# Splitting expert weights in place in three slots, and moving a second shared chunk ahead of the experts

## The chip, the cores and the metric

One core of a Trainium2 chip runs the whole kernel in one launch. The metric is the time of the launch on the device in microseconds (us). The engines are TensorE (PE), VectorE (DVE), ScalarE (ACT), GpSimd (POOL) and SyncE (SP, which only issues DMAs here).

## The reference

Two transformer layers on x of 4 x 1024 tokens by 256 channels, f32. Each block is `x = layernorm(x + block(x))`: a wave attention over heads, an FFN with blockwise 4-bit quantised operands, a window attention, and last a mixture of experts, which is what the change touches:

```python
scores = softmax(xt @ Wr)                       # 4096 tokens, 8 experts
topk_w, topk_idx = top_k(scores, 2); topk_w /= topk_w.sum(-1)
g = silu(einsum('th,ehd->etd', xt, Wg)); u = einsum('th,ehd->etd', xt, Wu)
out_all = einsum('etd,edh->eth', g * u, Wd)     # hidden size 512 per expert
out = sum(out_all[topk_idx, tok] * topk_w)      # of the two experts chosen
shared = silu(x @ Sg) * (x @ Su) @ Sd           # a ninth expert, for all tokens
return out + shared
```

## The kernel before, in words

Matrix products are made in three passes (`three`, L1604 to L1606): each f32 operand is split into a high part in the PE's rounded f32 format and a low part, the rest, and hi*hi, hi*lo and lo*hi are summed. So each operand needs an ACT copy (the high part) and a DVE or POOL subtraction (the low part).

The code is one list of instructions per engine; its order is written by hand and engines meet at semaphores. After the window attention (a loop over 8 chunks of 512 tokens, `step` and `step_chunk`) the last block runs in these stages.

*Shared weights.* SP loads the shared expert (`experts[E]`, 1.5 MB) into `raw[:, 1]` and expert 0 into `raw[:, 0]`. Inside the attention, ahead of its last three steps, ACT copies `SWh` (L623) and DVE subtracts `SWl` (L1378). POOL has the deviations of the norm.

*Logits.* PE transposes each chunk (`rows_transposed`), ACT copies it to `rx`, two buffers (`rows_copied`, L592), PE multiplies it by the router's weights (`logits`). SP stores each finished chunk of X to DRAM (`tokens`, `x_kept`); after them it loads expert 1.

*Routing.* DVE finds the two best experts of all tokens by some fifteen small operations (L1402 to L1437), PE sums one-hot rows over tokens (L1915, L1916, semaphore `d_pre`), DVE computes places in a list by expert (L1441 to L1489: `pos`, `of_tile`, `in_tile`, `in_row`), ACT scales `in_tile` (L642, 32 operations), PE multiplies the two (`token_table`, L1924), and DVE copies the result to `token_of` (L1493): for each of 71 tiles of 128 places the tokens in it. PE does the first two gate_up groups of shared chunk 0 in between (it waits for `d_cnt` and the table), and the rest of that chunk behind the table.

*A shared chunk* (`shared(c, h)` on PE, ACT and DVE): for j = 0 to 3 PE multiplies gate and up (12 matmuls of 512 columns), ACT takes silu (`gs`, L658), DVE the product (`hb`, L1521), ACT its high part (`Hh`, L664), DVE its low part (`Hl`, L1525). Then PE transposes the next chunk of X (`x_transpose`, L1909, 8 matmuls), ACT and DVE split it (`DTh`, `DTl`, L633 and L1386), and PE multiplies down (48 matmuls of 256 columns), which DVE adds to X. In all 48 + 8 + 48 matmuls. Expert 0 is split by ACT (L645) and DVE (L1497).

*Rows by expert.* POOL reads tokens by index, a tile per indirect DMA (`fetch`, L879), into one of six stages, and stores groups of up to four tiles to `tokens_by_expert` (`keep`, L886, semaphore `d_rows`). ACT's queue loads `xe` from there, three tiles ahead. POOL's list: tiles 0 to 7, load expert 2, split expert 1, load expert 3, groups 2 to 7, then for each further expert: wait until the one two before it is done (`cum_tiles`, `e_dn`), split (two operations, L874 and L876), load the one two ahead into `raw`, and for e = 2 and 3 the next eight and the last two groups of reads.

*Expert tiles.* 71 tiles; tile i of expert e multiplies gate and up with `EWs` at `e % 2 * SLOT` (a high and a low copy of the expert's weights), ACT silu (L676), DVE product (L1549), PE transposes it (L1978), ACT and DVE split it (L681, L1553), PE multiplies down, DVE copies to `ye` (L1561), SP stores it to `expert_outputs`. Tiles 0 to 2 and the last four are written out, the rest is a loop of pairs.

*The end.* Shared chunks 1 to 7 run behind the tiles. POOL meanwhile gathers the two expert rows of each token (`gather`, L922, 8 indirect DMAs a chunk, 64 in all, ahead of any deviation), DVE adds them times the gate (`gated`, L1505, between its products), takes statistics, POOL the deviation (`deviation4`), ACT normalises, SP stores y.

## Time and profile before

| | us |
|---|---|
| median of 3 runs | 1294.0 (1293.58 to 1297.88) |
| the profiled execution | 1290.87, span 1289.1 |
| PE busy | 1062.1 (82%), 6040 matmuls |
| DVE busy | 798.8 (62%) |
| ACT busy | 471.4 (37%) |
| POOL busy | 452.2 (35%) |

All times of the trace are microseconds from the start of the span. A group of rows gives the line of the kernel, the engine, the operation and output<-inputs. "Idle before" names what ended an idle time; "issue" means that the profile shows nothing the engine waited for. The granted clock is a share of the full 2.4 GHz of PE; its lower level is 1.2 GHz. PE's matmuls are pipelined, so one that is listed at 0.39 us starts 0.23 us behind the one before it at the upper level.

### The profile page before, as it was taken

The page shows a single profiled execution, that of the slowest core. Times are in us where ns is not written, and L with a number is a line of the kernel's source. Part 1 is how long each engine was busy: PE and PEld are TensorE (multiplying, and loading weights), DVE is VectorE, ACT ScalarE, POOL GpSimd, SP SyncE. Part 2 cuts the span into 40 slices and gives each one's busy share as a digit, 9 for nine tenths or more (in the row PEclk, how much of TensorE's full clock was granted, in tenths as well). Part 3 has the DMA queues.
Part 4 walks back from the last instruction along what each step waited for, and adds up shares of the span by engine and source line. Part 5 has one row for each costly group of instructions (what it writes and reads, how often), then busy time and mean ns, then how long its engine had stood idle before and what let it go on. Part 6 is the DMA issues. An engine that isn't in the chain of part 4 may idle for free.

```text
span 1289.1 us, 19492 instructions
## 1 busy us (share of the span) xinstructions
PE 1062.1 (82%) x6040; PEld 926.6 (72%) x6041; DVE 798.8 (62%) x1345; ACT 471.4 (37%) x820; POOL 452.2 (35%) x385
## 2 busy tenths in 40 slices
PE   5599843699999999989377885899999999316996
PEld 4477633699999989979355774788888887215886
DVE  7978898899999877874842331334444443104787
ACT  6636433244444445655241220222323222001345
POOL 3202022245554462311058277743044002771011
PEclk9999976899999999989678896999999998657999
DMA  6100100000000003102035346431211111330002
GB/s 256 50 17 1 74 0 29 1 1 1 0 0 0 1 1 119 34 33 99 0 115 193 117 147 193 150 128 57 98 57 49 55 51 53 104 105 25 1 17 115
DMA packets 40053, 82.05 MB, mean 64 GB/s; under 512 B 5826, under 2 KB 28100, under 8 KB 38596
## 3 DMA queue, kind: packets, MB, share of 16 engines
q0 software_dynamic: 9840, 36.19, 8.9%
q1 hardware_dynamic: 19652, 35.53, 7.4%
q10 hardware_dynamic: 10512, 9.70, 2.5%
q8 instruction: 29, 0.48, 0.2%
q14 instruction: 20, 0.16, 0.0%
HBM read 54.65 MB, written 26.74 MB: 63 GB/s over the span
## 4 chain that ended last, share of the span: by engine, by line
PE 48%; issue 17%; DVE 14%; DVEq 9%; POOL 5%; ACT 3%; another core or an unknown queue 2%; POOLq 1%; DMA 1%; ACTq 0%
PE PS L1604 13%; PE PS L1606 12%; PE PS L1605 12%; POOL gathered L922 5%; PE PS L1978 3%; PE PS L1728 2%; DVEq L1135 2%; DVEq L1240 2%; PE PS L1633 1%; DVEq L1252 1%; DVEq L1148 1%; DVE hx L1147 1%; PE PS L1962 1%; PE PS L1889 1%
## 5 line engine op out<-in xcount | busy, mean ns | idle before, releaser
L1549 DVE TENSOR_TENSOR hb<-PS,gs 128x512 f32<-128x512 f32 x71 | 49.1, 692 | 174.3 <-ACT gs L676 142.2
L1604 PE MATMUL PS<-EWs,xeh 128*128 x284 | 124.1, 437 | 1.6 <-DVE xel L1543 1.6
L1605 PE MATMUL PS<-EWs,xeh 128*128 x284 | 115.1, 405 | 0.0
L1606 PE MATMUL PS<-EWs,xel 128*128 x284 | 114.7, 404 | 0.0
L676 ACT ACTIVATE gs<-PS 128x512 f32<-128x512 f32 x71 | 42.5, 598 | 180.6 <-PE PS L1606 147.9
L1604 PE MATMUL PS<-EWs,heh 128*128 x284 | 87.8, 309 | 20.4 <-issue 17.4
L1604 PE MATMUL PS<-WGh,bxh 128*128 128x352 f32 x256 | 87.2, 340 | 20.6 <-DVE hv L1234 14.3
L922 POOL DMA_INDIRECT gathered<-expert_outputs,pos x64 | 60.7, 949 | 116.6 <-DMA expert_outputs<-ye 97.4
L1728 PE MATMUL PS<-WD,htf 128*128 128x256 f32 x384 | 88.5, 380 | 1.6 <-ACT htf L483 1.5
L681 ACT ACTIVATE heh<-PS 128x512 fp32r<-128x512 f32 x71 | 42.5, 598 | 122.9 <-PE PS L1978 85.2
L874 POOL TENSOR_TENSOR EWs<-raw,zrow 128x3072 fp32r<-128x3072 f32 x7 | 47.6, 6806 | 108.4 <-PE PS L1606 108.4
L1605 PE MATMUL PS<-WGl,bxh 128*128 128x352 f32 x256 | 84.3, 329 | 0.0
L1606 PE MATMUL PS<-WGh,bxl 128*128 128x352 f32 x256 | 84.3, 329 | 0.0
L1553 DVE TENSOR_TENSOR hel<-PS,heh 128x512 fp32r<-128x512 f32 x71 | 49.1, 692 | 56.1 <-ACT heh L681 46.3
L1606 PE MATMUL PS<-EWs,hel 128*128 x284 | 81.6, 287 | 0.0
L1605 PE MATMUL PS<-EWs,heh 128*128 x284 | 81.5, 287 | 0.0
L1728 PEld LDWEIGHTS PS<-WD,htf 128*128 128x128 f32 x384 | 71.2, 190 | 10.9 <-ACT htf L483 2.5
L1604 PEld LDWEIGHTS PS<-EWs,heh 128*128 128x128 f32 x284 | 55.1, 194 | 21.6 <-issue 21.6
L1604 PE MATMUL PS<-xh,WQh 128*128 128x512 f32 x128 | 52.8, 413 | 20.5 <-DVE WQl L970 13.2
L1604 PEld LDWEIGHTS PS<-EWs,xeh 128*128 128x128 f32 x284 | 56.1, 198 | 16.4 <-issue 3.1
L1604 PEld LDWEIGHTS PS<-WGh,bxh 128*128 128x128 f32 x256 | 49.6, 194 | 24.3 <-issue 15.5
L1606 PEld LDWEIGHTS PS<-EWs,xel 128*128 128x128 f32 x284 | 55.8, 196 | 11.5
(345 smaller groups left out, 3097.3 us busy)
## 6 DMA issues: line engine op xcount, KB each, us to landing
raw<-experts POOLq DMA_DIRECT2D x6, 1536.0 KB
expert_outputs<-ye SPq DMA_DIRECT2D x71, 128.0 KB
xe<-tokens_by_expert ACTq DMA_DIRECT2D x69, 128.0 KB
raw<-experts SPq DMA_DIRECT2D x3, 1536.0 KB, 7.1
xraw<-xT SPq DMA_DIRECT2D x8, 512.0 KB, 4.9
X<-x SPq DMA_DIRECT2D x1, 4096.0 KB, 16.8
tokens<-X SPq DMA_DIRECT2D x8, 512.0 KB, 3.1
y<-X SPq DMA_DIRECT2D x8, 512.0 KB, 2.6
```

The lines of the kernel that those rows point to most:

```text
L676: act.activation(gs[:, h], PS[:, 2], ACT.Silu).then_inc(e_si, 1)
L681: act.activation(heh[:, h].rearrange("p a c -> p (a c)"), PS[:, 4 + h], ACT.Copy).then_inc(e_hhi, 1)
L874: pool.tensor_tensor(hi, src, zrow[:, :].unsqueeze(1).to_broadcast([P, EW // D, D]), ALU.add)
L922: pool.indirect_dma_start(out=gathered[c][:, j, t], out_offset=None, in_=YS, in_offset=bass.IndirectOffsetOnAxis(ap=pos[:, j, 4 * c + t:4 ...
L1135: dve.drain()
L1549: dve.tensor_tensor(hb[:, h], PS[:, 3], gs[:, h], ALU.mult).then_inc(e_hb, 1)
L1553: dve.tensor_tensor(hel[:, h].rearrange("p a c -> p (a c)"), PS[:, 4 + h], heh[:, h].rearrange("p a c -> p (a c)").bitcast(F32), ALU.subtr ...
L1604: pe.matmul(out_, wh, vh, start=first, stop=False)
L1605: pe.matmul(out_, wh, vl, start=False, stop=False)
L1606: return pe.matmul(out_, wl, vh, start=False, stop=last_)
L1728: mm = pe.matmul(PS[:, 7, i * D:(i + 1) * D], htf[:, i, k], WD[:, k], start=k == 0, stop=k == FT - 1)
L1978: t = pe.transpose(PS[:, 4 + h, j * P:(j + 1) * P], hb[:, h, j * P:(j + 1) * P], ident)
```

## The change

1. `EWs` gets three slots (`SLOTS`); expert e lies in slot (e + 2) % 3. The raw weights of an expert are loaded onto the low half of its slot (`raw_of`), and the low part is written over them. `raw` is gone; `shared_raw` lies on `SWl` in the same way. DVE computes `slot_of_tile` by five small operations, and PE loads it as a register beside the expert's number. POOL splits expert 0 too, right behind the window attention; a load of e waits until expert e - 3 is done.
2. `rx` has six buffers. Chunks 0 and 1 of it feed `DTh` and `DTl` directly; chunks 2 to 7 are stored by SP to `tokens_transposed` (`XTD`), and ACT's queue loads one at a time back into `late_rows`. PE's `x_transpose` is gone. As `Hh`, `gs`, `hb` lie on `rx`, ACT waits for all six stores (`xt_kept`) before the first shared silu.
3. Two shared chunks (`AHEAD`) are computed before the tiles, beside the routing. For their first six j (`ON_POOL`) ACT copies up to `ups` and POOL makes `hb` and `Hl` (`early`); the last two j stay on DVE, behind `token_of`. `SWl` moves behind the attention. PE's list there: gate_up(0, 0..2), places, gate_up(0, 3), down 0, gate_up(1, 0..3), token_table, down 1.
4. POOL's list of reads, loads and splits is in another order; at the end it gathers seven chunks, makes the first deviation, gathers the eighth. DVE's `gated` parts start a chunk later and so lie denser. `deviation4` uses a semaphore in place of drains.

The diff, cut to its core:

```diff
+SLOTS = 3
+AHEAD = 2
+ON_POOL = 6
+RX = 6
...
-            sp.dma_start(raw[:, 0], experts[0]).then_inc(d_raws[0], 16)
+            sp.dma_start(raw_of[2][:], experts[0]).then_inc(d_raw, 16)
...
+            with sp.Fori(0, NCH - 1) as c:
+                rows_kept(c)
+            transposed_kept(2)
+            transposed_kept(3)
+            rows_kept(NCH - 1)
             sp.wait_ge(d_shi, 1)
-            sp.wait_ge(d_slo, 1)
-            sp.dma_start(raw[:, 1], experts[1]).then_inc(d_raw, 16)
+            sp.wait_ge(d_lg, 1)
+            sp.dma_start(raw_of[0][:], experts[1]).then_inc(d_raw, 16)
+            for c in range(4, NCH):
+                transposed_kept(c)
...
@@ ACT @@
+            for n in range(AHEAD):
+                x_high(n, n, rx[:, n])
             for c in range(5, NCH):
                 rows_copied(c)
...
+            def early(c, j):
+                n = 4 * c + j
+                act.wait_ge(d_gu, n + 1)
+                wait(act, p_hb, n - 1)
+                act.activation(gs[:, j % 2], PS[:, 2 + 2 * (j % 2)], ACT.Silu)
+                act.activation(ups[:, j % 2], PS[:, 3 + 2 * (j % 2)], ACT.Copy).then_inc(d_si, 1)
+                act.wait_ge(p_hb, n + 1)
+                hidden_high(c, j)
+            act.wait_ge(xt_kept, 16 * (NCH - AHEAD))
+            for n in range(ON_POOL):
+                early(n // 4, n % 4)
             act.wait_ge(d_tile, 1)
...
-            act.activation(EWs[:, 0:EW], raw[:, 0], ACT.Copy).then_inc(d_shi, 1)
...
@@ POOL @@
+            pool.wait_ge(d_raw, 32)
+            split_expert(0)
+            for n in range(ON_POOL):
+                j = n % 4
+                pool.wait_ge(d_si, n + 1)
+                pool.tensor_tensor(hb[:, j % 2], gs[:, j % 2], ups[:, j % 2], ALU.mult).then_inc(p_hb, 1)
+                pool.wait_ge(d_hhi, n + 1)
+                pool.tensor_tensor(Hl[:, j], hb[:, j % 2], Hh[:, j].bitcast(F32), ALU.subtract).then_inc(p_hlo, 1)
...
             def load_expert(e):
-                pool.wait_ge(w_ready, e - 1)
-                pool.dma_start(raw[:, e % 2], experts[e]).then_inc(d_raws[e % 2 + 1], 16)
+                if e >= SLOTS:
+                    used = pool.value_load(cum_tiles[0:1, e - SLOTS:e - SLOTS + 1], min_val=1, max_val=NE)
+                    pool.wait_ge(e_dn, used)
+                    pool.tensor_tensor(freed[:], zrow[:, 0:4], zrow[:, 0:4], ALU.add)
+                pool.dma_start(raw_of[(e + 2) % SLOTS][:], experts[e]).then_inc(d_raw2, 16)
...
             load_expert(2)
             split_expert(1)
-            load_expert(3)
-            pool.wait_ge(d_dn, 2)
-            gather_tokens(2, 8)
-            for e in range(2, E):
-                split_expert(e)
-                if e + 2 < E:
-                    load_expert(e + 2)
-                if e < 4:
-                    gather_tokens(8 * (e - 1), min(8 * e, len(GROUPS)))
+            pool.wait_ge(d_dn, 2 * AHEAD)
+            gather_tokens(2, 4)
+            loaded(2)
+            gather_tokens(4, 9)
+            load_expert(3)
+            gather_tokens(9, 13)
+            loaded(3)
+            gather_tokens(13, 17)
+            load_expert(4)
+            loaded(4)
+            gather_tokens(17, len(GROUPS))
+            for e in range(5, E):
+                load_expert(e)
+                loaded(e)
...
-            for c in range(NCH):
+            for c in range(NCH - 1):
                 gather(c)
+            deviation4(0, 0, 2)
+            gather(NCH - 1)
...
@@ DVE @@
-            dve.wait_ge(d_shi, 1)
-            dve.tensor_tensor(SWl[:], raw[:, 1], SWh[:].bitcast(F32), ALU.subtract).then_inc(d_slo, 1)
             for c in range(NCH - 2, NCH + 1):
                 step(c, c % 2)
...
+            for n in range(AHEAD):
+                x_low(n, n, rx[:, n])
+            dve.wait_ge(d_shi, 1)
+            dve.tensor_tensor(SWl[:], shared_raw[:], SWh[:].bitcast(F32), ALU.subtract).then_inc(d_slo, 1)
             dve.drain()
             dve.wait_ge(d_lg, NCH)
...
@@ PE @@
+            pe.wait_ge(d_slo, 1)
+            pe.wait_ge(d_xlo, 1)
+            for j in range(3):
+                gate_up(0, j)
+            places()
+            gate_up(0, 3)
+            down_s(0)
+            pe.wait_ge(d_xlo, 2)
+            for j in range(4):
+                gate_up(1, j)
+            token_table()
+            down_s(1)
             x_transpose_e(0, 0)
             tile(0, 0, first=True)
+            pe.wait_ge(d_add, 2 * AHEAD)
```

## Rows read from the trace of the kernel before

**Rows 1.** The page, part 4: the chain that ended last, by engine
```profile
PE 48%; issue 17%; DVE 14%; DVEq 9%; POOL 5%; ACT 3%; another core or an unknown queue 2%; POOLq 1%; DMA 1%; ACTq 0%
```

**Rows 2.** Windows: stretch, length, busy (count) by engine, granted clock, DMA share, GB/s
```profile
613.24:649.48 36.24, 13.66 (x98) 10.77 (x96) 30.93 (x64) 14.31 (x36) 0.00 (x0) 0.66 0.00 0
669.49:1084.07 414.58, 373.36 (x2129) 322.39 (x2129) 151.36 (x283) 104.60 (x212) 169.21 (x98) 0.93 0.33 106
1084.07:1172.40 88.33, 28.46 (x107) 22.09 (x108) 6.76 (x9) 5.94 (x9) 60.75 (x64) 0.60 0.33 97
1172.40:1289.10 116.70, 106.41 (x613) 92.68 (x613) 88.08 (x197) 48.49 (x83) 9.94 (x20) 0.95 0.09 37
```

**Rows 3.** Timeline, DVE and PE in the attention loop: start, us, operation, [idle <-releaser]
```profile
567.30 3.36 DVE L1378 TENSOR_TENSOR SWl<-raw,SWh 128x3072 fp32r<-128x3072 f32 x1 [3.39 <-ACT SWh L623]
...
572.38 0.77 PE L1604 MATMUL PS<-XTh,QKh 128*128 128x512 f32 x1 [5.11 <-DVE X L1315]
```

**Rows 4.** Timeline, POOL, DVE and ACT around the routing
```profile
598.43 0.20 POOL L838 TENSOR_TENSOR cnm<-cnm,crs 128x4 f32<-128x4 f32 x1
...
613.24 0.42 DVE L1402 TENSOR_REDUCE rt<-PS 128x32 f32<-128x256 f32 x1 [16.31 <-PE PS L1889]
...
623.05 1.22 DVE L1386 TENSOR_TENSOR DTl<-PS,DTh 128x1024 fp32r<-128x1024 f32 x1
...
637.78 9.82 ACT L642 ACTIVATE in_tile<-in_tile,C 128x142 f16<-128x142 f16 x32 [20.95 <-DVE in_tile L1482]
...
648.31 0.23 DVE L1493 TENSOR_SCALAR token_of<-PS 128x71 int32<-128x71 f32 x1 [1.30 <-PE PS L1924]
...
673.98 0.60 ACT L676 ACTIVATE gs<-PS 128x512 f32<-128x512 f32 x1 [5.27 <-PE PS L1606]
```

**Rows 5.** DVE and POOL side by side; then min/median/max and mean of POOL operations
```profile
185.97 1.76 DVE L1149 SCALAR_TENSOR_TENSOR wq<-wq,wq 128x1536 f32<-128x1536 bf16 x1
...
187.81 4.25 POOL L762 TENSOR_TENSOR wrow<-wq,wsc 128x1536 f32<-128x1536 f32 x1 [15.52 <-DVE wq L1149]
...
189.47 4.20 DVE L1149 SCALAR_TENSOR_TENSOR wq<-wq,wq 128x1536 f32<-128x1536 bf16 x1
...
L762 POOL TENSOR_TENSOR bq<-bx,qsc x16: 1058/1062/2375, 197.6 to 423.1; 128x512 f32<-128x512 f32 x16
...
L874 POOL TENSOR_TENSOR EWs<-raw,zrow 128x3072 fp32r<-128x3072 f32 x7 | 47.6, 6806 | 108.4 <-PE PS L1606 108.4
```

**Rows 6.** Windows, expert tiles from one silu to another, undisturbed
```profile
863.78:1077.69 213.91, 213.91 (x1292) 187.33 (x1291) 91.73 (x172) 63.25 (x129) 41.45 (x7) 1.00 0.20 64
```

**Rows 7.** Windows, POOL's indirect reads of tokens alone (count), then clock and DMA
```profile
683.90:724.92 41.02, 22.32 (x24) 0.75 0.66 215
759.87:807.63 47.76, 29.86 (x32) 0.75 0.66 217
827.49:843.86 16.37, 6.46 (x7) 0.79 0.78 238
```

**Rows 8.** Gathers (group), PE beside them and at a chunk's end, windows of chunks
```profile
L922 POOL DMA_INDIRECT gathered<-expert_outputs,pos x64 | 60.7, 949 | 116.6 <-DMA expert_outputs<-ye 97.4
...
1097.40 1.04 PE L1909 MATMUL PS<-C,X 128*128 128x128 f32 x8
...
1132.50 0.37 PE L1604 MATMUL PS<-SWh,Hh 128*128 128x256 f32 x1 [2.43 <-issue]
...
1230.23:1247.64 17.41, 17.41 (x105) 15.48 (x104) 15.06 (x37) 5.83 (x9) 3.06 (x5) 1.00 0.00 1
...
1265.05:1289.10 24.05, 13.76 (x84) 12.16 (x82) 16.64 (x42) 15.72 (x30) 3.12 (x8) 0.88 0.33 132
```

**Rows 9.** The page, part 6: DMA issues, KB each, us to landing
```profile
raw<-experts SPq DMA_DIRECT2D x3, 1536.0 KB, 7.1
xraw<-xT SPq DMA_DIRECT2D x8, 512.0 KB, 4.9
tokens<-X SPq DMA_DIRECT2D x8, 512.0 KB, 3.1
```

More of the change, by code:

```diff
@@ L185, in build @@
         place["at"] = kept + TOP
-        rx = sb("rx", [P, 2, KD, CH])
+        rx = sb("rx", [P, RX, KD, CH])
+        place["at"] = kept + TOP + 8 * 1024
         cw = sb("cw", [P, 3, KD, D])
@@ L232, in build @@
         slot_at = place["at"]
-        EWs = sb("EWs", [P, 2 * SLOT], F32R)
+        EWs = sb("EWs", [P, SLOTS * SLOT], F32R)
+        raw_of = [nc.alloc_sbuf_tensor_at(f"raw_of{n}", [P, EW], F32, offset=base + slot_at + 4 * (n * SLOT + EW)) for n in range(SLOTS)]
+        hi_of, lo_of = ([EWs[:, n * SLOT + i * EW:n * SLOT + (i + 1) * EW] for n in range(SLOTS)] for i in range(2))
+        place["at"] = slot_at - 8 * 1024 - 16 * 1024 - 4 * 1024
+        late_rows = sb("late_rows", [P, KD, CH])
         place["at"] = slot_at
@@ L652, in normalise, with shared @@
                     last_.then_inc(d_ln, 1)
-            def shared(c, h, after=True, chunks=()):
-                for j in range(4):
-                    act.wait_ge(d_gu, 4 * c + j + 1)
-                    wait(act, d_hb, 4 * c + j - 1)
-                    act.activation(gs[:, j % 2], PS[:, 2 + 2 * (j % 2)], ACT.Silu).then_inc(d_si, 1)
-                    if chunks:
-                        normalise(chunks[j // 2], 2 * (j % 2), 2 * (j % 2) + 2)
-                    act.wait_ge(d_hb, 4 * c + j + 1)
-                    if j == 0:
-                        wait(act, d_dn, 2 * c)
-                    act.activation(Hh[:, j], hb[:, j % 2], ACT.Copy).then_inc(d_hhi, 1)
-                if after:
-                    x_high(c + 1, 1 - h, 0)
+            def shared(c, js=range(4), chunks=((), (), (), ())):
+                for j in js:
+                    n = 4 * c + j
+                    act.wait_ge(d_gu, n + 1)
+                    act.wait_ge(p_hb, min(n - 1, ON_POOL))
+                    wait(act, d_hb, n - 1 - ON_POOL)
+                    act.activation(gs[:, j % 2], PS[:, 2 + 2 * (j % 2)], ACT.Silu).then_inc(d_si, 1)
+                    for piece in chunks[j]:
+                        normalise(*piece)
+                    act.wait_ge(d_hb, n + 1 - ON_POOL)
+                    hidden_high(c, j)
+                    if j == 1 and AHEAD <= c < NCH - 1:
+                        act.wait_ge(d_xlo, c + 1)
+                        load_rows(c + 1)
+                if AHEAD <= c < NCH - 1:
+                    x_high_late(c + 1)
             def x_high_e(i, h):
@@ L694, in tile @@
                         rows(i + 3, 1 - h)
-            shared(0, 0)
+            shared(1, range(2, 4))
             x_high_e(0, 0)
@@ L1570, in tile @@
                     y_out(i - 1, 1 - h)
-            shared(0, 0)
+            dve.wait_ge(p_hlo, ON_POOL)
+            shared(1, range(2, 4))
             x_low_e(0, 0)
+            added(1)
             tile(0, 0, first=True)
@@ L2017, in _ @@
             h_transpose_e(NE - 1, 0)
-            down_e(NE - 1, 0, expert_of(NE - 1) % 2 * SLOT)
+            down_e(NE - 1, 0, slot_of(NE - 1))
             pe.wait_ge(e_y, NE)
-            for c in range(1, NCH):
-                shared(c, c % 2, c < NCH - 1)
+            for c in range(AHEAD, NCH):
+                pe.wait_ge(d_xlo, c + 1)
+                for j in range(4):
+                    gate_up(c, j)
+                down_s(c)
 OUT_SHAPE = (P, NT, D)
```

258 lines of the change are left out of this document (136 added, 122 removed).

## The prediction, made before the change was run

> **What bounds the kernel now.** I read the page first, and there the chain that ended last [rows 1]. TensorE (PE) leads the chain with 48%, but "issue" has 17%: time in which the engine waited for nothing that the profile shows. "Issue" lies in the second half for the most part, so I cut that into stages with the windows view [rows 2]. From 613.24 to 649.48 PE is busy for 13.66 of 36 us: VectorE (DVE) works out the routing alone. From 669.49 to 1084.07 run 71 expert tiles. From 1084.07 to 1172.40 PE is busy for 28.46 of 88.33 us at a granted clock of 0.60 (a mix of its two levels, 1.2 and 2.4 GHz), while GpSimd (POOL) issues 64 gathers. After that PE is the bound: five shared chunks at 17.41 us each with PE busy throughout [rows 8], then the end of the last.
>
> **Expert tiles.** Undisturbed, 43 tiles take 213.91 us, 4.975 each, PE busy all the time (129 activations, three a tile) [rows 6]. There are three stretches in which POOL issues the indirect reads of tokens (24, 32 and 7 of them). In these four, four and two tiles took 41.02, 47.76 and 16.37 us [rows 7]; at 4.975 a tile, 21.1, 27.9 and 6.4 us are lost, 55.4 for 63 reads: 0.88 us a read, hardly dependent on the length of the stretch. Weights are never what a tile waits for there. Such stretches take from all engines, with "issue" as the reason.
>
> **The gathers at the end.** 64 gathers, 1.25 us apart (0.95 busy and 0.30 idle) [rows 8]. PE does its first 16 us or so of work at speed, then one matmul each 2.8 us, of which 2.43 are "issue" [rows 8]. In the 88.33 us it starts 107 matmuls [rows 2], two more than a shared chunk has (105 by the windows of a chunk [rows 8]).
>
> The Trainium skill (Runtime: NRT & Kernel Launch, Instruction fetch mechanics) says that an engine streams its own code and that the cost is mostly hidden. If that held here, nothing in this stretch would depend on the gathers and only the chunk that is moved could be won: 17.4 us at the end in place of the 24 below, a total near 1276. The row of 2.43 us does not agree with hidden cost if code it is; no row names the cause, so I go by the loss per gather.
>
> **The change, part by part** (times in the clock of the trace of before).
>
> 1. *SWl leaves the attention loop.* DVE waits 3.39 us for SWh and then takes 3.36 us for SWl, and behind that PE waits 5.11 us for X [rows 3]. SWh stays where it is on ScalarE (ACT). Without SWl and its wait DVE can take the last residual rows when their matmuls end, near 567.3 instead of 570.6 to 572.2: 3.9 us earlier. PE then no longer falls to the lower clock: the matmul at 572.38 took 0.77 us. Value 5 us, bounds 3.5 and 6. SWl itself goes ahead of the logits, where DVE is idle for 16.31 us [rows 4].
>
> 2. *GpSimd's split of expert 0 takes that cover.* It is two operations of 6.81 us [rows 5], from 598.6 (behind the last deviation [rows 4]) to 612.5. A DVE operation that reads SBUF beside it is held: "wq" at 189.47 took 4.20 us beside a POOL operation that ended at 192.06, and 1.76 us at 185.97, alone [rows 5]. The two x_low (1.22 us each [rows 4]) and SWl (3.36) therefore run after 612.5 and end near 618.3. ACT's copies of chunks 6 and 7 into rx wait for the x_low, so the last logits come near 618 too, instead of 613.24: +5.1 us. If DVE were not held: +0.8 (two x_high of 1 us before the copy of chunk 5).
>
> The Trainium skill (SBUF — State Buffer, Who interferes with whom) says that a DVE operation with two SBUF inputs and a GpSimd one that reads SBUF block each other for a whole instruction. The trace agrees with 4.20 against 1.76 us. It is the rule that speaks most against this change, since both x_low, SWl, most of the routing and GpSimd's products are of these kinds.
>
> 3. *Six stores of transposed rows, and ACT's wait for all of them.* ACT's first silu now waits for xt_kept. On SP's queue stand tokens for chunk 7, experts[1] and four stores of 512 KB, 4 MB from 604.7 on. A store of 512 KB lands in 3.1 us and 1.5 MB in 7.1 [rows 9], so about 15 us in line: 619.5. PE meets it with gate_up(0,0) and (0,1), up to 623.8, so this wait costs little. Bounds 0 and 5.
>
> 4. *Routing beside two shared chunks.* PE's places() now stands behind gate_up(0,2), which waits for the silu of n=0 near 622: the copy of tot, which stood behind the x_low at 623.05, goes from 624.2 to 629.2. From there 13.6 us of DVE work lead to in_tile [rows 4]. Beside it lie POOL's 12 products, 1.06 us each by its operation of that shape [rows 5], or 1.2, in a chain of 3.4 us per n with ACT (silu 0.60 [rows 4], copy and Hh of the same shape, product 1.2, rest hand-over), from 622 to about 646. Each can hold DVE once: between 0 and 14.4 us; I take 7, as half of the DVE operations have one SBUF input or read PSUM. in_tile is ready near 650. ACT's 32 operations on it (9.82 us) follow; they also stand behind the six early(n), which end near 648. DVE's in_row takes its 9.2 us and is followed by the slot arithmetic (1.3) and added(0) (1.3). So token_of comes at 661 to 662 instead of 648.31: +13.5.
>
> 5. *What that delays.* ACT may not start the first tile's silu before the first rows are kept in DRAM, 15.1 us behind token_of. Before, the silu at 673.98 [rows 4] came 25.7 us behind token_of, since the whole of shared(0) down lay between. Now down_s(1) (5.7 us of matmuls) ends by about 669, so the silu is at 677: +3 us, with two chunks done instead of one. Expert 0's split on ACT and DVE (2.75 and 3.35 us) is gone from this path, in the cover of that wait. Bounds: no hold at all, token_of at 654.6, silu at 669: -5; every product held and the silu chain late: +8. Value +3.
>
> 6. *Three places for weights, x_transpose gone.* In the experts no tile waited for weights, so a third place wins nothing there. The 63 reads of tokens inside the loop stay, now in pieces of 8, 20, 16, 16 and 3 between splits: at 0.88 us each the loss stays 55. PE has one more load of a register per tile, behind matmuls that fill 4.975 us: 0 to 7 us, value 1. x_high_late and x_low_late beside tiles 68 and 69: 1. Together +2. Rows for tile 5 are kept near 699, about when it runs: cover, but thin.
>
> 7. *The end.* One chunk fewer, and 56 gathers ahead of the first deviation instead of 64: 8 x 1.25 = 10.0 us less of the slow stretch. PE at its end has done chunk 2 and a few matmuls, as before chunk 1 and two. So the five chunks and the rest behind 1172.40 become four and the rest: -17.41. The eight transposes per chunk (0.8 us net, a group of 1.04 [rows 8]) go: PE's chunk is 16.6, three times 0.8 won = -2.4. But the gated sums are pushed together: DVE has 15.06 us of work in its fullest chunk [rows 8], and shared(6) gets two parts more (0.8 each), so it takes about 17.7: +0.3. The last gets a part and one set of statistics more: +2.5 on the 24.05 of the last stretch. The eight gathers of chunk 7 come later, beside a running chunk: at 0.88 to 1.1 us each up to 9, but PE kept its speed for some 15 us of the first stretch, so 3. Sum: -10.0 -17.4 -2.4 +0.3 +2.5 +3 = -24; bounds -29 and -17. late_rows is issued at j=1 and wanted 5.5 us later, against 4.9 for a load of that size [rows 9]: it just fits.
>
> **Sum.** -5 +3 +2 -24 = -24 us on a span of 1289.1, whose run took 1290.87; the median of the three runs is 3.1 above that. Taken off the median of 1294.0: 1270, and since parts 4 and 6 were both taken from their dear side, I set 1268.
>
> **The rivals.**
> - *No hold between DVE and GpSimd.* Parts 2 and 4 then give 0.8 instead of 5.1 and the first silu is 5 us early: 1268 - 8 = 1260. Against it: the 4.20 us row. For it: in the stretch from 637.78 ACT, not DVE, sets the pace. 15%.
> - *The moved chunk is all that is won.* Gather(7) costs PE its full 9 us, or the slow stretch ends by something other than the count of gathers: 1268 + 8 = 1276. For it: in the loop even 7 reads cost 6.4 us. 15%.
> - *Slower: the loss belongs to the stretch, not the read.* The reads now come in five pieces instead of three. At 18.5 us a piece (55.4 / 3) they cost 92 instead of 55: +37, so 1305. It decides from a fixed cost of 13 us a piece. Against it: the 7 reads cost 6.4 us. 7%.
> - *The front delays the experts by its full bound* (+8, and late rows for tile 5, +5): 1278. 8%.
> - The forecast itself: 50%. The 5% that are left: 3 for no change, by several of the bounds at once, one each for a further cause on either side.
>
> The range reaches from 1249 (forecast with part 7 at -29, part 5 at -5 and some of the loop's loss) to 1285 (the forecast with part 7 at -17 and the front's bound). A measurement of this kernel can tell 0.3%, 4 us, from no change. From the cases: faster 0.50 + 0.15 + 0.15 + 0.08 and the one further, with one given to "same", 0.88; same 0.04; slower 0.08.
>
> **What would show it.** Right: PE's wait for X at 572 shrinks to about 1 us; x_low and SWl in the trace last far longer than 1.2 and 3.4 us or start after POOL's split; token_of comes later relative to the logits (48 us instead of 35 behind 613.24, less the shift); the expert stage keeps some 415 us; from its end to the end of the span 181 us instead of 205, with one matmul each 2.8 us until 6 us behind the 56th gather. Wrong: waits of PE for EWs or xe in the expert stage, a stage that differs by more than 10 us, a silu that waits for xt_kept by more than 5 us, or a chunk at the end that is longer than 17.4 us.

## The result, and the profile of the changed kernel

The kernel got slower: 1304.1 us (median of 10 executions) against 1294.2 us (10 of the kernel before), a ratio of 1.0075 with a 95% interval of 1.0056 to 1.0095. The forecast was 1268, range 1249 to 1285. The profiled execution has a span of 1301.3 us, 12.2 more than before; the medians differ by 9.9, and 3.7 of the 12.2 are no work of the change (the attention loop starts that much later in this execution, see below).

To see where the 12.2 us come from I cut both traces at ACT's silus (the first and the last of the 71 tiles, the first of the late shared chunks) and at the logits' reduce. The windows of both kernels, columns as in [rows 2] (the engines in the order PE, PEld, DVE, ACT, POOL; PEld is PE's loading of weights). Before:

```profile
613.24:673.98 60.74, 32.74 (x194) 26.86 (x192) 42.49 (x77) 21.07 (x46) 17.00 (x12) 0.72 0.17 59
673.98:1077.69 403.71, 364.58 (x2090) 315.33 (x2089) 149.13 (x279) 103.41 (x210) 164.72 (x98) 0.94 0.33 105
1077.69:1089.41 11.72, 9.62 (x41) 7.77 (x40) 2.23 (x4) 1.20 (x3) 2.79 (x3) 0.71 0.13 41
1089.41:1289.10 199.69, 129.53 (x708) 110.55 (x706) 94.84 (x206) 54.42 (x92) 67.90 (x82) 0.81 0.19 63
```

After:

```profile
615.36:675.49 60.13, 51.95 (x274) 40.28 (x273) 46.28 (x77) 24.02 (x58) 26.58 (x21) 0.83 0.08 23
675.49:1118.31 442.82, 373.36 (x2088) 314.17 (x2089) 150.46 (x280) 104.11 (x212) 173.64 (x105) 0.95 0.32 102
1118.31:1127.11 8.80, 6.78 (x41) 5.66 (x40) 2.23 (x4) 1.20 (x3) 1.00 (x1) 1.00 0.10 32
1127.11:1301.30 174.19, 110.55 (x564) 90.42 (x562) 86.68 (x195) 48.80 (x83) 70.77 (x83) 0.79 0.27 88
```

Up to the first tile's silu +1.5, the tiles +39.1, between them and the shared chunks -2.9, the end -25.5: together +12.2. The end did what was forecast (-24). The stage for which I had forecast +2 took 39 more.

Its PE work is the same (2088 and 2090 matmuls), and the granted clock is no lower. What is new is on the page in the group of the first matmul of each tile's gate and up. Before:

```profile
L1604 PE MATMUL PS<-EWs,xeh 128*128 x284 | 124.1, 437 | 1.6 <-DVE xel L1543 1.6
```

After, and the chain by engine that answers to [rows 1]:

```profile
PE 46%; DVE 14%; issue 10%; DVEq 9%; POOL 9%; another core or an unknown queue 5%; ACT 3%; POOLq 2%; DMA 2%; ACTq 0%
...
L1685 PE MATMUL PS<-EWs,xeh 128*128 x284 | 122.8, 432 | 36.1 <-issue 34.4
...
L1685 PEld LDWEIGHTS PS<-EWs,xeh 128*128 128x128 f32 x284 | 55.4, 195 | 62.4 <-issue 52.8
```

34 us idle in front of one line, put down to "issue": no engine, no semaphore and no DMA is named. "Issue" as a share of the chain has even fallen (17 to 10%), because the end has less of it; a share over the whole span hides a cost that is new in one stage. The timeline shows the place. Before:

```profile
1014.43 0.66 PE L1978 MATMUL PS<-C,hb 128*128 128x128 f32 x4
1014.91 0.50 PE L1604 MATMUL PS<-EWs,xeh 128*128 x1
```

After:

```profile
1047.29 0.66 PE L2050 MATMUL PS<-C,hb 128*128 128x128 f32 x4
1048.43 0.50 PE L1685 MATMUL PS<-EWs,xeh 128*128 x1 [0.48 <-issue]
```

From the transposes of hb to the first matmul of the next tile it is 1.14 us instead of 0.48. What the change adds between them in `tile` is only `at = slot_of(i)`, a load of a register; the waits for semaphores there were there before. The transposes wait for hb: in the trace of before DVE has it ready at 1014.37 and they start at 1014.43. The tiles beside which POOL does not read come every 5.665 us (median from silu to silu) instead of 4.98: 0.69 x 70 = 48 us. Beside the reads of tokens 46.3 us are lost instead of 55.1 (the stage less 70 medians), which gives 9 back: 39. In the last four tiles, which are written out so that the index is a constant, the extra is smaller: 5.37 us a tile instead of 4.96. So a part of the 0.69 us comes with an index that is a register of the loop; how, is not shown.

The front, by the timelines of DVE, POOL and ACT of the changed kernel, for [rows 3] and [rows 4]:

```profile
567.54 1.65 DVE L1380 SCALAR_TENSOR_TENSOR X<-PS,sinv,X 128x256 f32<-128x256 f32 x4
...
590.91 1.41 DVE L1403 BATCH_NORM_STATS2 st<-X 128x6 f32<-128x256 f32 x4
...
601.89 8.85 DVE L1449 TENSOR_TENSOR DTl<-rx,DTh 128x1024 fp32r<-128x1024 f32 x2 [8.36 <-ACT DTh L650]
610.66 3.35 DVE L1467 TENSOR_TENSOR SWl<-shared_raw,SWh 128x3072 fp32r<-128x3072 f32 x1
615.36 0.42 DVE L1472 TENSOR_REDUCE rt<-PS 128x32 f32<-128x256 f32 x1 [1.36 <-PE PS L1970]
...
661.03 0.23 DVE L1580 TENSOR_SCALAR token_of<-PS 128x71 int32<-128x71 f32 x1 [0.51 <-PE PS L1997]
...
595.18 6.71 POOL L914 TENSOR_TENSOR EWs<-raw_of,zrow 128x3072 fp32r<-128x3072 f32 x1
602.04 7.62 POOL L916 TENSOR_TENSOR EWs<-raw_of,EWs 128x3072 fp32r<-128x3072 f32 x1
...
610.83 1.02 ACT L615 ACTIVATE rx<-PS 128x1024 f32<-128x1024 f32 x1 [6.21 <-DVE DTl L1449]
...
618.45 0.60 ACT L677 ACTIVATE gs<-PS 128x512 f32<-128x512 f32 x1 [0.41 <-PE PS L1687]
...
675.49 0.60 ACT L721 ACTIVATE gs<-PS 128x512 f32<-128x512 f32 x1 [5.66 <-DMA tokens_by_expert<-even_rows]
```

The first x_low is held until POOL's split ends (609.66) and the second follows at once, ACT's copy waits for them, and the first silu of the experts waits for the rows in DRAM: as forecast, link by link. To size the front one needs a common point, for a statistics operation of the attention loop starts at 542.43 in the trace of before and at 546.14 in this one, and in the twelve traces of the experiments anywhere from 542.58 to 546.95, whichever kernel it is. From that operation to the last BATCH_NORM_STATS2 of the attention (594.68 before) it is 52.25 us before and 44.77 after; in two further traces of the old front it is 52.75 and 52.73, and in the ten further traces with SWl behind the attention 44.7 to 44.8. From there to the first tile's silu it is 79.30 before and 84.58 after. Five experiments leave this front as it is, and there it comes to 84.61 to 85.46, so a difference below 1 us in it means nothing.

### The profile page after: what moved, and what is told of

The parts are those of the page before. It is cut to its first block, busy times and chain, and to the rows that moved or that the text cites. A ratio compares the mean times of both kernels' runs of the same rounds, so it can differ in the third digit from the quotient of the medians.

```text
span 1301.3 us, 19649 instructions
## 1 busy us (share of the span) xinstructions
PE 1072.4 (82%) x5976; PEld 920.4 (71%) x5977; DVE 805.7 (62%) x1337; ACT 471.7 (36%) x825; POOL 485.2 (37%) x404
## 4 chain that ended last, share of the span: by engine, by line
PE 46%; DVE 14%; issue 10%; DVEq 9%; POOL 9%; another core or an unknown queue 5%; ACT 3%; POOLq 2%; DMA 2%; ACTq 0%
PE PS L1685 13%; PE PS L1687 11%; PE PS L1686 11%; PE PS L1809 2%; DVEq L1200 2%; PE PS L2050 2%; POOL Hh L929 2%; DVEq L1305 2%; POOL even_rows L929 2%; POOLq L915 2%; POOL EWs L916 1%; PE PS L1714 1%; POOL Hl L929 1%; DVEq L1213 1%
## 5 line engine op out<-in xcount | busy, mean ns | idle before, releaser
L1685 PE MATMUL PS<-WGh,bxh 128*128 128x352 f32 x256 | 88.3, 345 | 20.1 <-DVE hv L1299 13.6
L1685 PEld LDWEIGHTS PS<-EWs,xeh 128*128 128x128 f32 x284 | 55.4, 195 | 62.4 <-issue 52.8
L1685 PEld LDWEIGHTS PS<-EWs,heh 128*128 128x128 f32 x284 | 55.1, 194 | 18.8 <-issue 18.8
L1685 PE MATMUL PS<-DTh,SWh 128*128 128x512 f32 x128 | 53.9, 421 | 16.1 <-issue 12.9
L914 POOL TENSOR_TENSOR EWs<-raw_of,zrow 128x3072 fp32r<-128x3072 f32 x8 | 54.3, 6785 | 28.1 <-DMA raw_of<-experts 28.1
```

Of the source, the lines that this page charges most:

```text
L914: pool.tensor_tensor(hi, raw, zrow[:, :].unsqueeze(1).to_broadcast([P, EW // D, D]), ALU.add)
L1685: pe.matmul(out_, wh, vh, start=first, stop=False)
```

## Experiments

Ratios are against runs of the kernel before on the same chip. Two theories stood at the start: PLACE, that the load is exposed because it stands behind the transposes that wait for hb; and NUMBER, that a third load costs wherever it stands.

**1. The old kernel with its own load in that place.** Two loads, as before, one of them moved.

```diff
-                e = expert_of(i)
                 if not first:
                     h_transpose_e(i - 1, 1 - h)
+                e = expert_of(i)
```

> The kernel before, with one edit: PE reads the expert's number of a tile behind the four transposes of hb instead of ahead of them. Still two register loads a tile. Place theory (a load behind the transposes is exposed, 0.66 us a tile in the trace of after): 5.63 us a tile instead of 4.975, about +40 to +46 us on 1294. Number theory (it is the third load that costs, wherever it stands): no change, 1294.

Measured: 1331.2 us, ratio 1.0348 (1.0327 to 1.0370), a tile each 5.71 us, stage 441.4. The waits of PE between 880 and 1070, away from POOL's reads (waits in total, times, longest):

```profile
PE PS L1604 <- issue: 18.3, 33, 0.6
```

In the same stretch the changed kernel has

```profile
PE PS L1685 <- issue: 16.8, 33, 0.6
```

One line moved by two lines costs the old kernel more than the whole change. The place alone suffices. Here too the last four tiles take less, 5.43 us instead of 4.97, while those of the loop take 0.73 more.

**2. The old kernel with a third load, ahead of the transposes.**

```diff
                 e = expert_of(i)
+                expert_of(i)
```

> The kernel before, with a third register load a tile, a second reading of the expert's number ahead of the transposes. Place theory: covered by the matmuls that are queued, 4.98 us a tile, 1294 within 3. Number theory: some 40 us more.

Measured: 1301.2 us, ratio 1.0115 (1.0089 to 1.0142), a tile each 5.335 us (0.36 more), the wait now in front of the transposes:

```profile
PE PS L1978 <- issue: 6.7, 18, 0.4
```

Neither theory holds alone. PLACE expected nothing, NUMBER 40 us, and it was 15. The trace has 8 of it in the stage: 0.36 x 70 = 25 less 16.5 that the loss beside the reads fell; of the 12.2 us by which its span is longer, 3.5 are a later start of the attention. Every second tile has a gap of 0.40 and takes some 5.5 us, the others take 5.1 and show no gap. One load ahead of the transposes is covered, a second not wholly.

**3. The changed kernel with its third load ahead of the transposes.**

```diff
                 e = expert_of(i)
+                at = slot_of(i)
                 if not first:
                     h_transpose_e(i - 1, 1 - h)
-                at = slot_of(i)
```

> The changed kernel, with the load of slot_of_tile moved ahead of the transposes of hb. Place theory: 4.98 us a tile again, 1304 - 44 = 1260 (the rest of the change then gives about -34 against before, as the stages outside the tiles and the shorter loss beside the reads suggest). Number theory: 1304, unchanged.

Measured: 1273.4 us, ratio 0.9882 (0.9851 to 0.9914), a tile each 5.26, stage 418.1. It is the second experiment from the other side: 0.28 us a tile remain. The move alone turns a change that loses 0.75% into one that wins 1.2%.

**4. The changed kernel without the added loads.** The place of the weights is worked out from the expert's number, which is in a register anyway.

```diff
-                at = slot_of(i)
+                at = (e + 2) % SLOTS * SLOT
...
-                    before = slot_of(i - 1)
+                    before = (expert_of(i - 1) + 2) % SLOTS * SLOT
```

> The changed kernel, with the place in EWs computed by register arithmetic from the expert's number, (e + 2) % 3, and no load of slot_of_tile: two loads a tile, none behind the transposes. Both theories: 4.98 us a tile, about 1260. If the arithmetic with a remainder of three costs PE's sequencer time behind the transposes, some tenths of a us a tile more, 10 to 20 us above a_early.

Measured: 1261.6 us, ratio 0.9825 (0.9792 to 0.9858), a tile each 4.975. Windows:

```profile
672.79:1075.91 403.12, 363.05 (x2088) 316.05 (x2089) 149.81 (x280) 104.06 (x211) 173.82 (x105) 0.94 0.35 112
1075.91:1084.79 8.88, 6.79 (x41) 5.67 (x40) 2.23 (x4) 1.20 (x2) 0.82 (x1) 1.00 0.09 31
1084.79:1259.20 174.41, 110.36 (x564) 90.54 (x562) 86.63 (x195) 48.81 (x83) 70.77 (x84) 0.79 0.27 88
...
1197.00:1213.60 16.60, 16.60 (x98) 14.70 (x97) 14.50 (x31) 5.81 (x10) 9.05 (x10) 1.00 0.31 96
```

The stage is back at 403.1 (before 403.7) and the whole wins 1.75% of 1286.3 us: 22.5 us of the 24 forecast. So the added load is the only step that failed by much. It also settles the rival on the reads: they now stand in five pieces, and the stage loses 54.9 us beside them, before 55.1 in three; a fixed cost of 18.5 us a stretch would have made it 92. But the 54.9 are not all a price of reads: two tiles (10.27 and 8.39 us from silu to silu) lose 8.7 of them, and there ACT waits 8.90 us for rows to land in DRAM. The last row is a shared chunk beside which POOL issues the eight gathers of chunk 7 (1198.4 to 1208.4): PE is busy for all of its 16.60 us. Eight gathers cost a running chunk nothing, where I had put 3.

That row raised a question with more in it than the first. The 56 gathers ahead of it cost some 60 us and these eight none: is it their number or the length of the row? The other experiments are built on this kernel. Each group ran on its own chip, whose kernel before had a median of 1286.3 us for experiments 1 to 4, 1296.1 for 5 to 7, 1293.3 for 8 to 10 and 1288.1 for 11 and 12, so ratios of different groups can't be compared to better than some tenths of a per cent.

**5. Gathers in six pieces.** Each piece waits until PE begins the next chunk.

```diff
-            for c in range(NCH - 1):
-                gather(c)
-            deviation4(0, 0, 2)
-            gather(NCH - 1)
+            k = 0
+            for n, some in enumerate((10, 11, 11, 11, 11, 10)):
+                if n:
+                    pool.wait_ge(d_dn, 2 * (AHEAD + n))
+                for _ in range(some):
+                    gather(k)
+                    k += 1
+                if n == 3:
+                    deviation4(0, 0, 2)
```

> Built on the kernel with its places by register arithmetic (span 1259.2, 0.9825 of before). POOL's 64 gathers of expert rows are no longer issued in a row of 56 and a row of 8, but as 10, 11, 11, 11, 11 and 10, each piece let go when PE begins the next of the six shared chunks 2 to 7; the deviation of chunks 0 and 1 follows the fourth piece. All else is as it was. Theory RUN (the forecast's reading: a loss sets in only after some 15 us of reads in a row, and a short piece costs a chunk nothing, as the 8 gathers of 1198 to 1209 did): a piece takes 12.5 to 14 us of a chunk's 16.6, so all six chunks keep 16.6 to 17, PE's clock stays at its upper level, and the time from the first late silu to the end is 6 x 16.7 + 12 = 112 to 120 us in place of 174.4: near 1203 us, ratio about 0.94. Theory COUNT (each gather costs PE 0.9 us wherever it stands once the first have gone): the chunks come to about 16.6 + 10 = 26 us each, the sum to the end stays 165 to 175, ratio 0.98.

Measured: 1224.1 us, ratio 0.9445 (0.9406 to 0.9484). The window from the first late silu to the end:

```profile
1086.83:1221.30 134.47, 105.32 (x564) 91.02 (x562) 87.47 (x195) 48.76 (x83) 72.12 (x84) 0.92 0.35 114
```

and the waits there, of PE behind 1084 and of DVE behind 1100 (total, times, longest):

```profile
PE PS L1689 <- DVE Hl L1613: 8.2, 6, 2.9
...
DVE hb L1609 <- issue: 14.4, 9, 3.6
```

134.5 us instead of 174.4 with the same number of gathers, so the number is not the cause. But the chunks took 17.9, 19.2, 20.6, 20.8 and 21.3 us, not 16.7. PE now waits for DVE, which has the gaps of "issue" itself.

**6. Is POOL what holds the x_low?** Expert 0's split goes to ACT and DVE.

```diff
-            split_expert(0)
...
+                if n == 2:
+                    act.activation(hi_of[2], raw_of[2][:], ACT.Copy).then_inc(d_ehi, 1)
...
+            dve.wait_ge(d_ehi, 1)
+            dve.tensor_tensor(lo_of[2], raw_of[2][:], hi_of[2].bitcast(F32), ALU.subtract).then_inc(w_ready, 1)
```

> Built on the same kernel. GpSimd's split of expert 0 (6.7 and 7.6 us, 591.6 to 606.1) is given to ACT (the high part, behind the third early silu) and DVE (the low part, behind the hidden products of chunk 1, ahead of the first tile's x_low), 2.8 and 3.4 us. Theory HOLD (DVE's two x_low took 7.7 us together only because POOL read SBUF beside them): each x_low takes 1.2 us again, SWl ends near 605, the logits end 4 to 5 us earlier, and the first tile's silu comes near 668 to 669 instead of 672.8: ratio about 0.979 of before, 4 us less than the kernel it is built on. Rival: the hold is not POOL's doing (the x_low waits for the copies out of PSUM, or ACT's chain sets the pace later anyway): x_low stays long or the first silu stays at 672 to 673, and the low part on DVE costs up to 3 us.

Measured, by the timelines of DVE and ACT:

```profile
601.79 2.36 DVE L1451 TENSOR_TENSOR DTl<-rx,DTh 128x1024 fp32r<-128x1024 f32 x2 [8.38 <-ACT DTh L651]
...
610.21 0.43 DVE L1474 TENSOR_REDUCE rt<-PS 128x32 f32<-128x256 f32 x1 [2.78 <-PE PS L1974]
...
615.91 0.60 ACT L678 ACTIVATE gs<-PS 128x512 f32<-128x512 f32 x1 [3.02 <-DMA tokens_transposed<-rx]
...
673.96 0.60 ACT L724 ACTIVATE gs<-PS 128x512 f32<-128x512 f32 x1 [8.86 <-DMA tokens_by_expert<-even_rows]
```

The hold is POOL's: both x_low take 2.36 us instead of 8.85, and from the last BATCH_NORM_STATS2 (590.81) to the logits' reduce it is 19.4 us, after 24.45 in the changed kernel. The Trainium skill (SBUF — State Buffer, Who interferes with whom) states such a block between a DVE operation with two inputs in SBUF and a GpSimd one that reads SBUF; these rows agree. But of the 5 us only 1.4 to 2.3 reach the first tile (83.15 us behind that operation, after 84.58 to 85.46): the first early silu waits 3.02 for a store that was covered before, then PE, then the rows. Ratio 0.9758 (0.9702 to 0.9813), which can't be told from experiment 4.

**7. Four products on GpSimd instead of six.**

```diff
-ON_POOL = 6
+ON_POOL = 4
...
-            for j in range(4):
+            for j in range(2):
                 gate_up(1, j)
             token_table()
+            for j in range(2, 4):
+                gate_up(1, j)
             down_s(1)
```

> Built on the same kernel. GpSimd makes the hidden products of four n instead of six; the other two (chunk 1's first) join the two that ACT and DVE make behind token_of, and PE's token table stands ahead of them. In the kernel it is built on ACT reaches in_tile only at 648.1, 6 us behind DVE's in_tile (642.0), because the fifth and sixth early silus wait 5.9 us for PE and 2.8 to 3.8 us for POOL. Theory CHAIN (ACT's early chain sets token_of): in_tile's scaling starts at 642, token_of comes near 652 to 654 instead of 658.3, and the first tile's silu 4 to 6 us earlier, near 668: ratio about 0.979. Rival: what is taken from ahead of token_of comes back behind it (two more silu chains of 1.4 to 3.4 us, then down_s of 5.7 us, ahead of the first tile): the first silu stays at 671 to 674.

Measured: ratio 0.9725 (0.9685 to 0.9765). ACT waits for in_tile now, no longer the other way round (timelines of ACT and DVE):

```profile
645.20 9.82 ACT L687 ACTIVATE in_tile<-in_tile,C 128x142 f16<-128x142 f16 x32 [8.00 <-DVE in_tile L1551]
...
656.78 0.22 DVE L1580 TENSOR_SCALAR token_of<-PS 128x71 int32<-128x71 f32 x1
```

token_of comes 65.4 us behind the last BATCH_NORM_STATS2 (591.34), after 71.0 in experiment 4 (658.34 less 587.36), yet the first tile's silu wins only 1.6 (83.8 after 85.4; 0.8 against the earliest of the same front). The rival, that it comes back behind token_of, is the better half of it.

**8. The reads of tokens in the expert stage paced too**, on experiment 5: four reads each four tiles, let go 12 tiles ahead.

```diff
                 for g in range(first, end):
+                    if g >= 4:
+                        pool.wait_ge(e_dn, 4 * g - 12)
...
-            gather_tokens(4, 9)
+            gather_tokens(4, 6)
             load_expert(3)
-            gather_tokens(9, 13)
+            gather_tokens(6, 7)
             loaded(3)
```

(and so on, one or two groups between the loads and splits of the later experts)

> Built on the kernel with paced gathers at the end (span 1221.3, 0.9445 of before). In the expert stage the reads of tokens are paced too: the group of four reads for tiles 4g to 4g+3 is let go when 4g - 12 tiles are done, so that from tile 4 on four reads (5 us) fall in each 20 us, with the splits of the experts between them. The waits are constants that suit this input's even routing; with very uneven routing this order could hang, so it is an experiment and not a kernel to keep. Now the stage loses 52.8 us beside 63 reads (404.5 less 70 tiles of 5.025). Theory RUN (the loss needs reads in a row for longer than about 15 us): only the first 14 or so reads can still cost, the stage comes to 360 to 370 us and the kernel to 0.91 to 0.92 of before. Theory COUNT (in the loop each read costs 0.88 us wherever it stands, since there even seven cost 6.4): the stage stays at 400 to 405 and the ratio at 0.944. At the end the six pieces showed 1.3 to 4.7 us lost by eleven gathers, 0.1 to 0.4 each; by that size the stage would be 365 to 380.

Measured: 1195.6 us, ratio 0.9245 (0.9203 to 0.9286). Windows of the tiles and of the end:

```profile
673.41:1041.81 368.40, 352.39 (x2089) 306.87 (x2089) 149.99 (x280) 103.78 (x212) 174.17 (x105) 0.99 0.39 123
1050.69:1188.10 137.41, 107.18 (x564) 92.04 (x562) 87.43 (x195) 48.78 (x83) 74.06 (x84) 0.90 0.35 111
```

The stage loses 17.7 us (368.4 less 70 x 5.01) instead of 52.8. My 0.88 us a read was a mean over reads that stood in stretches of 7, 24 and 32; it is no price of a read. And half of what is left has another cause. Two tiles, 11.06 and 8.23 us from silu to silu, lose 9.3 of the 17.7, and between them stands

```profile
704.36 0.60 ACT L726 ACTIVATE heh<-PS 128x512 fp32r<-128x512 f32 x1 [9.69 <-DMA tokens_by_expert<-Hh]
```

ACT, in its own order, waits there for the rows of tiles 8 to 11 to be kept in DRAM, and PE then waits 6.91 us for hel. POOL reads these rows only from 690.68 on, behind its split of expert 1, and stores them at 700.53, behind four reads more. This is the cover of part 6 of the forecast ("thin"), and it did not hold; the wait is 7.2 us or more in six of the experiments (1.82 in the changed kernel). No experiment moved these reads ahead of the split.

**9. Pieces of 13, 13, 12, 10, 9, 7** in experiment 5.

> Built on the kernel with paced gathers at the end. The pieces are 13, 13, 12, 10, 9 and 7 in place of 10, 11, 11, 11, 11 and 10. There the chunks came to 17.9, 19.2, 20.6, 20.8 and 21.3 us: PE waited for Hl, and DVE had gaps of issue, more so in the late chunks, where DVE has the gated sums as well. Theory DVE (what a gather costs now is time of DVE and ACT, so it is cheap while DVE has slack): the early chunks rise by about 0.5 us each, the late ones fall by 1 to 2, and the end comes 2 to 3 us earlier by the shorter last piece: ratio about 0.94. Rival RUN LENGTH (beyond 15 us in a row PE crawls again): 13 gathers take 16.2 us, nearly a whole chunk, so the first chunks go to 20 or more and the kernel is slower than with even pieces, 0.95.

Measured: ratio 0.9467 (0.9439 to 0.9494), chunks 24.5, 22.5, 23.1, 20.1 and 18.1 (this profiled execution, 1233.2 us, is the slowest of its five; their median is 1225.4). The rival was right for the long pieces, which cost far more than the 0.5 us of the theory, the theory for the late, short ones, and in sum nothing is won. Windows of 4 us around the first piece (PE busy, its count, granted clock), whose gathers start at 1088.35:

```profile
1096.00:1100.00 4.00, 4.00 (x21) 1.00 0.71 230
1100.00:1104.00 4.00, 3.18 (x28) 1.00 0.35 99
1104.00:1108.00 4.00, 1.77 (x8) 1.00 0.22 66
1108.00:1112.00 4.00, 3.11 (x13) 0.53 0.00 0
1112.00:1116.00 4.00, 4.00 (x13) 0.62 0.24 70
```

PE has full work for 12 us of gathers; in the next 8 us it is busy for 4.95, and after that it runs at a granted clock of 0.53, then 0.62, mostly at 1.2 GHz. The first five chunks take 108.5 us, with even pieces 99.9.

**10. All of it together:** experiments 4, 6, 7, 8 and 9.

> All together: places by arithmetic, GpSimd's products for four n, expert 0 split on ACT and DVE, reads paced in the loop, gathers in pieces of 13, 13, 12, 10, 9 and 7. At the front the two changes alone showed x_low back at 2.4 us for both (4.8 us earlier logits), and ACT no longer late for in_tile; each alone ended in another wait (ACT for PE, rows kept by POOL). If they add up, token_of comes near 652 and the first tile's silu at 667 to 670 in place of 673. The rest as in the two other kernels of this group: near 0.905 of before by theory RUN, 0.935 by COUNT.

Measured: 1184.5 us, ratio 0.9163 (0.9126 to 0.9200). The first tile's silu comes 81.5 us behind the last BATCH_NORM_STATS2 (85.4 in experiment 4), in the next two kernels 80.4 and 80.3. At token_of the two edits of the front simply add up: it comes 61.8 us behind that operation, with one of them alone at 66.7 and 65.4, with neither at 70.1 to 71.0. At the first tile they give 3 to 5 us together, and 1.4 to 2.3 and 0.8 to 1.7 alone; that each was the other's next wait is not shown by that.

**11. The same with even pieces**, and **12. in pieces of two and three**, let go behind each gate and up group:

```diff
+            for c in range(AHEAD, NCH):
+                for at, some in enumerate((2, 2, 2, 2, 3) if c < NCH - 1 else (2, 2, 2, 2, 1)):
+                    if at:
+                        pool.wait_ge(d_gu, 4 * c + at)
+                    elif c > AHEAD:
+                        pool.wait_ge(d_dn, 2 * c)
```

> The kernel with all changes together (0.9163, span 1180.7), with the gathers at the end in the even pieces of 10, 11, 11, 11, 11 and 10 again. With 13, 13, 12 its first chunks took 18.2, 23.9 and 23.6 us. If run length is what costs (PE had gaps of issue from 13 us behind the first gather of a piece, and then its clock fell), the first chunks come to 18 to 20 us, the late ones to 21, and the end is 3 to 5 us shorter: ratio about 0.913. If the loss is by the number of gathers and the state of DVE alone, the sum of the chunks stays and the ratio is 0.916.

> As the kernel beside it, but the same eleven gathers per chunk are let go in fives: two when the chunk begins, two behind each of the first three gate and up groups, three behind the fourth (in the last chunk one), so none stands more than three in a row (3.8 us). Theory RUN (the loss grows with the length of a row of gathers): nothing is lost but what DVE and ACT are held for a single gather, all chunks at 16.7 to 18 us, the end 10 us shorter than with even pieces, ratio about 0.905. Theory COUNT or DVE (each gather takes time of DVE and ACT wherever it stands, and late chunks have none to spare): the chunks stay at 18 to 21 us and the ratio within 0.3% of the kernel beside it.

Measured: 1176.0 us, ratio 0.9129 (0.9095 to 0.9164), and 1167.7 us, ratio 0.9068 (0.9036 to 0.9101). Windows of the latter, chunk by chunk:

```profile
1047.09:1063.80 16.71, 16.71 (x97) 14.77 (x96) 8.14 (x11) 5.89 (x10) 10.41 (x11) 1.00 0.37 114
1063.80:1080.90 17.10, 16.87 (x98) 14.86 (x97) 13.83 (x29) 5.93 (x10) 10.50 (x11) 1.00 0.37 115
1080.90:1098.00 17.10, 17.01 (x98) 14.86 (x97) 14.59 (x31) 5.91 (x10) 10.49 (x11) 1.00 0.39 119
1098.00:1114.70 16.70, 16.70 (x98) 14.79 (x97) 14.54 (x31) 5.91 (x10) 12.77 (x14) 1.00 0.35 109
1114.70:1131.60 16.90, 16.81 (x97) 14.73 (x96) 15.49 (x35) 7.60 (x13) 12.38 (x13) 1.00 0.48 149
1131.60:1167.60 36.00, 16.77 (x84) 14.30 (x82) 20.81 (x59) 17.67 (x34) 15.74 (x24) 0.74 0.37 135
```

Eleven gathers a chunk, DVE as full as before, and each chunk at 16.7 to 17.1 us; with even pieces they were 17.0, 17.2, 20.6, 22.7 and 19.9. The five chunks take 84.5 us, after 97.5. Number and DVE's work are the same in both, so what costs is how many gathers stand in a row. Whether it is the length of the row or the lack of pauses in it, these two kernels can't tell. This is the fastest version, 9.3% below the kernel before. Two limits: its waits in the expert stage are constants made for this input, and an order of groups, loads and splits that suits even routing can block itself with very uneven routing, so that part would have to be tied to the tiles of each expert first. And the last 36 us have slack: DVE waits 6.2 us there for ACT, which I did not pursue.

## Why the prediction was wrong

By its own parts, in its order.

1. *SWl out of the attention loop: -5, bounds 3.5 and 6. Measured -7.5* (52.25 to 44.77). The step that fell is "when their matmuls end, near 567.3": on the clock of before, DVE takes these rows at 563.8 (567.54 less the 3.7 us by which the execution started later), just when the wait for SWh used to begin. What ends near 567.3 are the matmuls of the next product (XTh, YTh); those that fill these rows (Zh, PTh) end by 564.4. PE's wait for X, forecast to shrink to about 1 us, is gone, and the granted clock behind it is 1.00 instead of 0.70.
2. *The hold of the x_low: +5.1. Measured +5.9* to the logits (18.56 to 24.45 us), and without POOL's split 19.40, which is the +0.8 I gave for no hold. Rival 1 falls.
3. *The wait for xt_kept: nothing.* Right (0.41 us idle at 618.45), and the cover was as thin as the 3.02 us of experiment 6 shows.
4. *token_of +13.5. Measured +16.5* (from 53.6 to 70.1 us behind the last BATCH_NORM_STATS2). I had seen that the early silus stand ahead of ACT's 32 operations, but put their end 30 us behind the logits (648 less 618.3); it was 35.5 (650.83 less 615.36), for twice in that chain ACT waits over 5 us for PE.
5. *The first tile: +3. Measured +5.3* (79.30 to 84.58), with the wait for the rows in DRAM last, as described. With part 1: -2 forecast, -2.2 measured.
6. *Three places in the loop: +2. Measured +39.* This is the step that failed, and within it one term: "one more load of a register per tile, behind matmuls that fill 4.975 us: 0 to 7 us, value 1". It measured 0.69 us a tile, 48 us. I asked whether PE has work in flight that covers the load, and took the whole tile as cover. The question was what stands ahead of the load in PE's own order: transposes that wait for hb and take half a microsecond, and behind it a matmul that needs its result. No row of the kernel before shows an exposed load, since both of its loads stand where they are covered (experiments 1 and 2 show that, no row did); I had a row for neither end of the range and made it narrow all the same. The Trainium skill (DMA: Bandwidth & Descriptors, Latency and other measured facts) gives a `tensor_load` a floor of about 600 ns. I did not weigh it; as an estimate from that page, 70 x 0.6 = 42 us would have been a rival on the slower side and would have named this outcome. The 0.69 us of the loop lie near it, the 0.41 and 0.46 us of the tiles written out below it. Of the rest of the part, reads in five pieces lose in sum what they lost in three (54.9 and 55.1 in experiment 4), but with the cover for the rows, called thin, gone: up to 9.7 us of ACT's wait (experiments 4 and 8).
7. *The end: -24, bounds -29 and -17. Measured -25.5.* The first late chunk -10.7, one chunk fewer -17.4, three chunks 0.7 shorter each -2.1, the last stretch +4.8 (28.9 instead of 24.05, forecast +2.5), the eight gathers beside a chunk 0 (forecast 3). Beside the gathers PE starts one matmul each 2.8 us, as in [rows 8]. The page of the Trainium skill weighed there (Runtime: NRT & Kernel Launch, Instruction fetch mechanics) does not fit these rows if that is their cause. The trace of before speaks against that: from 1100 to 1172 PE has 30 gaps of "issue", half of them 2.43 us, and among the DMA packets on record not one is of the kind "instruction". What the cause is no run here tells.

Without part 6 the sum was -26; experiment 4, which has just that, gives -22.5 by the ratio and -29.9 by the spans of the two traces. The slower case that I priced (the loss belongs to the stretch, 1305) has nearly the measured time and the wrong mechanism, and experiment 4 refutes it: that the two numbers meet is chance. "What would show it" listed a stage that differs by more than 10 us as a sign against the forecast; that is what came.

## What to carry to other kernels

A load of a register has no row of its own in a profile: for each one that a change adds to a loop, look at what stands directly ahead of it on its engine and what needs its value next, and count what it cost here, 0.7 us an iteration where matmuls that had just waited stood ahead of it, 0.3 for a second one in a covered place; arithmetic on a value that is already in a register costs nothing here. Before you price reads by what a stage loses beside them, look for the tiles that lose most and for what their engines wait for: here one wait for rows in DRAM was half of the last 17.7 us. The indirect reads of this kernel are cheap two or three at a time beside the work of other engines and dear in long rows: let the consumer's progress pace them. And a mean price taken from long rows (0.88 us a read) says nothing of short ones.

## What the runs showed of the hardware that I had not expected

- A register load behind matmuls that had to wait costs 0.69 to 0.73 us a tile in the loop and 0.41 to 0.46 in the tiles written out, where its index is a constant (the changed kernel and experiment 1). A second load next to a covered one costs 0.28 to 0.36 us a tile, most of it as a gap of up to 0.4 us on every second tile (experiments 2 and 3).
- The loss beside indirect DMAs depends on the length of their row: eleven gathers in twos and threes cost a 16.7-us chunk 0 to 0.4 us (1.1 in five chunks), 8 in a row nothing (experiment 4, beside a shared chunk; in the expert tiles [rows 7] seven reads stood beside a loss of 6.4 us, and the paced fours of experiment 8 beside 0.3 to 2.3 us each), 10 or 11 in a row between nothing and 7 us (14 to 19 in five chunks, experiments 11, 5 and 8), pieces of 9 to 13 from 19 to 25 in five chunks (experiments 10 and 9), and in a row of 56 PE starts one matmul each 2.8 us. What runs short is not shown: the profile says "issue" on PE, and on DVE in experiment 5, and records no load of instructions among the gaps.
- The same operation of the attention loop starts anywhere from 542.4 to 547.0 in the fourteen traces, whichever kernel it is, so that stages have to be compared from a point inside them.
